# A four-batch transformer decoder with an expert layer: expert blocks written out instead of looped, and its preparation joined to the stage

**Profile.** How to read it: one execution, slowest core, us unless ns; L and a number is a source line. 1 busy time by engine, 2 the same in 40 slices (tenths; PEclk the granted TensorE clock), 3 DMA queues, 4 the chain that set the end, 5 groups by cost and what they waited for, 6 DMA issues and landing times. The chain is left out here.

```text
span 1902.1 us, 33234 instructions
## 1 busy us (share of the span) xinstructions
PE 1574.2 (83%) x10671; PEld 1007.5 (53%) x10700; DVE 1171.8 (62%) x2890; ACT 805.3 (42%) x1600; POOL 562.6 (30%) x647
## 2 busy tenths in 40 slices
PE   4699797977998979699989796998878808999995
PEld 3243486443435854434368534443764407888884
DVE  6776455547754654488456546873445456878775
ACT  3266443332665334246653351566333443333331
POOL 4111055110112451001124410011240044777775
PEclk9799998987999989789999897999988958999997
DMA  6532114222512052243121422430214242434343
GB/s 202 93 50 64 33 28 147 70 76 39 68 45 45 16 156 65 76 56 46 46 50 35 153 48 74 64 57 24 37 35 145 100 91 46 68 62 65 62 64 50
DMA packets 111909, 130.84 MB, mean 69 GB/s; under 512 B 39654, under 2 KB 92798, under 8 KB 110230
## 3 DMA queue, kind: packets, MB, share of 16 engines
q1 hardware_dynamic: 86726, 80.35, 19.3%
q0 software_dynamic: 25040, 48.67, 11.7%
HBM read 81.45 MB, written 45.61 MB: 67 GB/s over the span
## 5 line engine op out<-in xcount | busy, mean ns | idle before, releaser
L1033 ACT ACTIVATE probs<-psa 128x512 f32<-128x512 f32 (+3 forms) x928 | 427.7, 516 | 396.2 <-PE psa L1387 237.5
L1174 DVE TENSOR_REDUCE negp<-psd 128x1 f32<-128x512 f32 (+3 forms) x768 | 384.3, 552 | 127.1 <-PE psd L1378 95.8
L1376 PE MATMUL psd<-ks,qs 96*128 96x512 bf16 (+3 forms) x768 | 267.4, 362 | 38.6 <-PEq L412 17.7
L1384 PE MATMUL psa<-qs,ks 98*128 98x512 bf16 (+3 forms) x768 | 251.8, 342 | 18.2 <-DMA qs<-mrow 12.3
L1323 PE MATMUL psv<-probs,v 128*32 128x512 f32 (+4 forms) x2048 | 236.2, 536 | 0.0
L852 POOL CAST mpiece<-negp 128x16 bf16<-128x16 f32 (+1 forms) x48 | 9.6, 200 | 614.7 <-DVE negp L1159 339.3
L1376 PEld LDWEIGHTS psd<-ks,qs 96*128 96x128 bf16 x768 | 76.9, 100 | 211.2 <-DVE negp L1174 136.2
L1179 DVE TENSOR_REDUCE negp<-psd 128x2 f32<-128x308 f32 x256 | 112.9, 474 | 84.2 <-PE psd L1488 82.4
L1796 POOL DMA_INDIRECT out<-y_out,table x72 | 115.2, 1600 | 69.4 <-DVE t L1865 51.4
L1384 PEld LDWEIGHTS psa<-qs,ks 98*128 98x128 bf16 x768 | 75.8, 100 | 90.3 <-ACT probs L1033 35.9
L1378 PE MATMUL psd<-hide_q,identb 128*128 128x128 bf16 x512 | 120.3, 238 | 0.0
(11 more groups left out here) (286 smaller groups left out, 3767.8 us busy)
## 6 DMA issues: line engine op xcount, KB each, us to landing
qs<-xq_pieces SPq DMA_DIRECT2D x192, 64.0 KB, 3.0
ks<-qk_pieces SPq DMA_DIRECT2D x78, 128.0 KB, 4.2
qs<-qk_pieces SPq DMA_DIRECT2D x156, 64.0 KB, 5.4
qk_pieces<-piece POOLq DMA_DIRECT2D x24, 384.0 KB, 3.9
w_raw<-w SPq DMA_DIRECT2D x16, 512.0 KB, 5.1
xq_pieces<-piece POOLq DMA_DIRECT2D x16, 384.0 KB, 3.2
y<-x SPq DMA_DIRECT2D x4, 1024.0 KB, 5.6
xr<-x SPq DMA_DIRECT2D x4, 1024.0 KB, 5.7
```

The costliest lines, as they stand in the source:

```text
L1033: nc.scalar.activation(probs[:, n % PR, off:], psa[:, n % NA, off:], ACT.Exp, scale=D ** -0.5).then_inc(exp_done, 1)
L1174: nc.vector.tensor_reduce(negp[:, slot_, a // CH, at:at + 1], psd[:, u % ND, 0:b - a], AX.X, ALU.max, negate=True).then_inc(d_free, 1)
L1376: last = nc.tensor.matmul(bank[:, 0:bnd - a], qs[0:KS, i // TPC, h, i % TPC * P:(i % TPC + 1) * P], ks[0:KS, h, a:bnd], start=True, stop=n ...
L1384: last = nc.tensor.matmul(bank[:, off:], ks[0:KSM, h, j * P:(j + 1) * P], qs[0:KSM, c, h, off:], start=True, stop=not diag)
```

**Starting point.**

- median of 3 runs: 1905.14 us (1901.35 to 1908.61)
- profiled execution: 1903.83 us, span 1902.1 us
- PE / DVE / ACT / POOL busy over the span: 83% / 62% / 42% / 30%
- expert stage, 1678 to 1727 us (one turn of the loop): PE busy: 47.68 of 49.00 us, granted clock 1.00
- the same, 1579 to 1629 us (the 12 blocks written out): PE busy: 49.57 of 50.00 us, granted clock 0.95
- mean granted TensorE clock, whole span: 0.901
- last matmuls of the expert stage begin: 1878.4 us

**Reference program.**

```python
def layer(x, ctx, mask):                                   # B=4, T=1024, C=256, H=16
    x = x + self_attention_and_mlp(layernorm(x))             # attention, then gelu MLP 256 -> 1024 -> 256
    x = x + cross_attention(ctx, layernorm(x), mask)         # 154 keys, K and V from ctx
    xt = layernorm(x).reshape(-1, 256)                       # 4096 tokens
    ew, ei = jax.lax.top_k(xt @ gate_w, 2)                   # 8 experts, two for each token
    ew = softmax(ew)
    mask = ei[None, :, :] == jnp.arange(8)[:, None, None]
    wE = jnp.sum(ew[None, :, :] * mask, axis=-1)
    h = gelu(jnp.einsum('td,edf->etf', xt, w1) + b1[:, None, :])         # 256 -> 512
    o = jnp.einsum('etf,efd->etd', h, w2) + b2[:, None, :]               # 512 -> 256
    y = _layernorm(xt[None, :, :] + o, ln_g[:, None, :], ln_b[:, None, :])
    return x + jnp.einsum('et,etd->td', wE, y).reshape(x.shape)
```

**Modification.** The expert stage's 72 blocks are written out on every engine; no hardware loop is left in it. The preparation is no block of its own any more: each engine does its part at the start of the stage's block, and waits there for what it needs (the moved biases and map; SyncE alone for the landed scatters), and the meeting of the engines and the clearing of semaphores between the two go. The signal slots_sent now comes from a GpSimd memset behind the scatters, and VectorE makes 12 of the 16 low parts of the weights behind it, then two x_low, then the other four; TensorE starts on 8 low parts and waits for all 16 ahead of the first down product. In each batch's middle stage y3's first transposes go ahead of the first half of the second MLP product pair, its norm_scale goes between the halves of hidden_low, and the two products for context values go behind the transposes of y2, with their copies behind VectorE's low_parts.

```diff
@@ -208,7 +208,7 @@
 
 def middle(more):
 
-    own = [(("mlp", 1, 0), 1), (("y3T", 0), KC), (("mlp", 1, 1), 1), (("xq", 0), KC)]
+    own = [(("y3T", 0), KC), (("mlp", 1, 0), 1), (("mlp", 1, 1), 1), (("xq", 0), KC)]
     if not more:
         return own + [(("y3T", 1), KC), (("xq", 1), KC)]
     own += [(("y1T", 0), KC), (("v", 0), TPC // 2), (("y3T", 1), KC)] + products(0, 1) + [(("xq", 1), KC), (("y1T", 1), KC)] + products(1, 2)
@@ -217,8 +217,8 @@
 
 def stages(more):
 
-    return ([("attn", banks(SELF))] + chunks("oT", KC) + chunks("proj", TPC // 2) + [("ctx", 2 * KC)]
-            + chunks("y2T", KC) + [(("mlp", 0), TPC // 2)] + middle(more)
+    return ([("attn", banks(SELF))] + chunks("oT", KC) + chunks("proj", TPC // 2) + [("ctx", KC)]
+            + [(("y2T", 0), KC), (("ctx_v", 0), 1), (("y2T", 1), KC), (("ctx_v", 1), 1)] + [(("mlp", 0), TPC // 2)] + middle(more)
             + [("xattn", banks(CROSS))] + chunks("xoT", KC) + chunks("xproj", TPC // 2) + chunks("y4T", KC) + [("gate", 1), ("rank", 1)])
...
@@ -1193,15 +1193,16 @@
                     left_by_one(dve, k, rest2[:, k], psd[:, u % ND, 0:S2], piece2[:, 0, k], xk_p1)
                 nc.vector.memset(heads_of(v2[:])[:, :, :, D], 1.0).then_inc(v2_ones, 1)
                 nc.vector.memset(v2[:, :, H * VH:], 1.0).then_inc(v2_ones, 1)
-                for kt in range(2):
-                    u = FIRST["ctx"] + KC + kt
+
+                def context_values(kt):
+                    u = FIRST["ctx_v", kt]
                     dve.wait_ge(d_full, u + 1)
                     nc.vector.tensor_copy(heads_of(v2[:])[:, kt, :, 0:D], by_head(psd[:, u % ND, 0:C])).then_inc(v2_ready, 1)
                     dve.wait_ge(v2_ready, kt + 1)
                     dve.sem_inc(d_free, 1)
 
-                def hidden_low(c):
-                    for f in range(FC):
+                def hidden_low(c, fs=range(FC)):
+                    for f in fs:
                         n = c * FC + f
                         dve.wait_ge(hid_hi, n + 1)
                         nc.vector.tensor_tensor(hidT[1][:, f, :], hid[:, n % 3, :], hidT[0][:, f, :].bitcast(F32),
@@ -1209,9 +1210,11 @@
 
 
                 low_parts(dve, FIRST["y2T", 0], group("y2T", 0), actT, 0)
+                context_values(0)
                 norm_scale(dve, NORMS["y2", 1], res, tok, 1)
                 hidden_low(0)
                 low_parts(dve, FIRST["y2T", 1], group("y2T", 1), actT, 1)
+                context_values(1)
                 if more:
                     dve.wait_ge(x_in, 16)
                     norm_sums(dve, NORMS["y0"], y0)
@@ -1219,13 +1222,14 @@
                 dve.wait_ge(xa_in, (b + 1) * (NCH * 16))
                 add_to_residual(dve, FIRST["mlp", 0], 0)
                 norm_sums(dve, NORMS["y3", 0], res, 0)
-                hidden_low(1)
+                hidden_low(1, range(FC // 2))
                 norm_scale(dve, NORMS["y3", 0], res, tok, 0)
+                hidden_low(1, range(FC // 2, FC))
                 if more:
                     dve.wait_ge(ln_done, NORMS["y0"] + 1)
                     norm_sums(dve, NORMS["y1"], y0)
+                low_parts(dve, FIRST["y3T", 0], group("y3T", 0), actT, 0)
                 add_pair(dve, FIRST["mlp", 1, 0], 1, 0)
-                low_parts(dve, FIRST["y3T", 0], group("y3T", 0), actT, 0)
                 if more:
                     norm_scale(dve, NORMS["y1"], y0, y1)
                 add_pair(dve, FIRST["mlp", 1, 1], 1, 1)
@@ -1405,15 +1409,17 @@
                     for k in range(KC):
                         last = nc.tensor.matmul(bank[:, 0:S2], xwk_s[:, k, kk * P:(kk + 1) * P], ctx_s[:, k, 0:S2], start=k == 0, stop=k == KC - 1)
                     last.then_inc(d_full, 1)
-                bank = claim(pe, FIRST["ctx"] + KC)
-                for k in range(KC):
-                    last = nc.tensor.matmul(bank[:, 0:C], ctx_s[:, k, 0:P], xwv_s[:, k, :], start=k == 0, stop=k == KC - 1)
-                last.then_inc(d_full, 1)
-                bank = claim(pe, FIRST["ctx"] + KC + 1)
-                for k in range(KC):
-                    for r in range(Q4):
-                        last = nc.tensor.matmul(bank[r * QW:(r + 1) * QW, 0:C], ctx_s[:, k, P:S2W], xwv_s[:, k, :], start=k == 0, stop=k == KC - 1)
-                last.then_inc(d_full, 1)
+
+                def context_values(kt):
+                    bank = claim(pe, FIRST["ctx_v", kt])
+                    for k in range(KC):
+                        if kt == 0:
+                            last = nc.tensor.matmul(bank[:, 0:C], ctx_s[:, k, 0:P], xwv_s[:, k, :], start=k == 0, stop=k == KC - 1)
+                        else:
+                            for r in range(Q4):
+                                last = nc.tensor.matmul(bank[r * QW:(r + 1) * QW, 0:C], ctx_s[:, k, P:S2W], xwv_s[:, k, :],
+                                                        start=k == 0, stop=k == KC - 1)
+                    last.then_inc(d_full, 1)
 
                 def down_pair(u, n):
                     bank = claim(pe, u)
@@ -1428,6 +1434,7 @@
                 for c in range(NCH):
                     pe.wait_ge(ln_done, NORMS["y2", c] + 1)
                     turn(pe, FIRST["y2T", c], tok, c)
+                    context_values(c)
                     if c:
                         pe.wait_ge(hidT_ready, FC)
                         for n in range(TPC // 2):
@@ -1448,10 +1455,10 @@
                             last = mm3(bank, cols(xwq_s, k, slice(kk * P, (kk + 1) * P)), cols(actT, k, cut(c)), k == 0, k == KC - 1)
                         last.then_inc(d_full, 1)
 
+                pe.wait_ge(ln_done, NORMS["y3", 0] + 1)
+                turn(pe, FIRST["y3T", 0], tok, 0)
                 pe.wait_ge(hidT_ready, NCH * FC)
                 down_pair(FIRST["mlp", 1, 0], 0)
-                pe.wait_ge(ln_done, NORMS["y3", 0] + 1)
-                turn(pe, FIRST["y3T", 0], tok, 0)
                 down_pair(FIRST["mlp", 1, 1], 1)
...
@@ -1591,11 +1599,11 @@
         k = slice(n, n + 1) if isinstance(i, int) else bass.ds(i * U + n, 1)
         return engine.value_load(block_map[0:1, row, k], min_val=0, max_val=most)
 
-    LOWS_FIRST = range(E)
-
     def low_of_expert(dve, n):
 
         w, e = EXPERT_LOADS[n]
+        if n >= E:
+            dve.wait_ge(raw_hi, n - E + 1)
         nc.vector.tensor_tensor(expert_lo[w][:, e, :], expert_raw[w][:, e, :], expert_hi[w][:, e, :].bitcast(F32), ALU.subtract).then_inc(expert_low, 1)
 
...
-    pre = [raw_hi, b_in, b_hi, b_lo, b_moved, fills, cleared_b, tab_in0, m_step, first_ready, map_ready, slots_sent]
-    with nc.Block() as block:
-        @block.sync
-        def _(sp):
...
-            sp.wait_ge(map_ready, 1)
-            for row in range(3):
-                sp.dma_start(block_map[0:1, row, :], map_i[0:M, row:row + 1]).then_inc(b_moved, 16)
-            sp.wait_ge(b_moved, 7 * 16)
-            sp.wait_ge(tab_in0, 32)
...
-            scatter(range(NT))
-            pool.sem_inc(slots_sent, 1)
-            pool.wait_ge(slots_out, (B + 1) * SCATTERS * 16)
...
-            dve.wait_ge(slots_sent, 1)
-            for n in LOWS_FIRST:
-                low_of_expert(dve, n)
-
-    nc.all_engine_barrier(sems_to_clear=range(min(s.num for s in pre), max(s.num for s in pre) + 1))
+    def prepare_sync(sp):
...
+        sp.wait_ge(map_ready, 1)
+        for row in range(3):
+            sp.dma_start(block_map[0:1, row, :], map_i[0:M, row:row + 1]).then_inc(b_moved, 16)
+        sp.wait_ge(b_moved, 7 * 16)
+        sp.wait_ge(tab_in0, 32)
+
+    def prepare_gpsimd(pool):
+        nc.gpsimd.iota(first[:], pattern=[[0, 1]], base=0, channel_multiplier=P,
+                       allow_small_or_imprecise_dtypes=True).then_inc(first_ready, 1)
+        nc.gpsimd.iota(chain_i[:], pattern=[[0, 1]], base=1, channel_multiplier=1).then_inc(first_ready, 1)
+        scatter(range(NT))
+        nc.gpsimd.memset(sent[:], 0.0).then_inc(slots_sent, 1)
+
+    def prepare_scalar(act):
...
+        for n, (w, e) in enumerate(EXPERT_LOADS[E:]):
+            if E + n >= len(EARLY):
+                act.wait_ge(raw_in[E + n - len(EARLY)], 16)
+            nc.scalar.copy(expert_hi[w][:, e, :], expert_raw[w][:, e, :]).then_inc(raw_hi, 1)
+
+    def prepare_vector(dve):
...
+        nc.vector.tensor_copy(map_i[:], map_f[:]).then_inc(map_ready, 1)
+        dve.wait_ge(slots_sent, 1)
+        for n in range(E + E // 2):
+            low_of_expert(dve, n)
...
@@ -1728,11 +1728,8 @@
 
     def loop(engine, step):
 
-        for s in range(U):
+        for s in range(BLOCKS):
             step(0, s)
-        with engine.Fori(1, BLOCKS // U) as i:
-            for s in range(U):
-                step(i, s)
 
     def wait(engine, semaphore, i, n, times=1):
 
@@ -1769,12 +1766,15 @@
     with nc.Block() as block:
         @block.sync
         def _(sp):
+            prepare_sync(sp)
+
             def step(i, s):
                 wait_landed(sp, i, s + AHEAD - U)
```

(129 more changed lines are left out.)

1 line of the change is left out of this document (added).

**Forecast.** The prediction took PE's work plus its gaps to bound the expert stage and watched PE in all three places; 6 + 6 + 10 = 22 us saved gave 1883 us, between 1873 and 1895.

**Outcome.** The edit saved 1.3% of the run time.

| | before | after |
|---|---|---|
| median, us | 1905.10 (1901.35 to 1908.61, 4 runs) | 1880.23 (1879.37 to 1882.47, 4 runs) |
| ratio of the times | | 0.9868, 95% interval 0.9836 to 0.9899 |
| profiled execution / span, us | 1903.8 / 1902.1 | 1882.5 / 1880.7 |
| PE / DVE / ACT / POOL busy over the span | 83% / 62% / 42% / 30% | 84% / 62% / 43% / 30% |

What follows compares the result with a forecast made beforehand.

Steps and rivals of the forecast that it cites:

- the loop's: Expert stage's loop turns: PE's gaps there vanish, five turns at about 1.2 us, 6 us saved.
- the entry: Start of the expert stage: scatters end 3.6 us earlier, low parts fill DVE's idle time, shorter meeting; 6 us saved.
- the middle stage: Each batch's middle stage: transposes fill PE's hidT_lo waits, part of the bank wait only moves; 2.5 us a batch, 10 us.
- the stage's length is PE's work plus PE's gaps, the blocks themselves stay as long as they are: Expert stage: PE, busy 47.68 of 49 us, sets its length, so written-out blocks save only the turns' 6 us.
- The way to the other side: Expert stage: fetching longer code costs PE 1.2 us every second block, 43 us against 22 saved, 1926 us; slower 0.03.

**Why the prediction came out: the sum held, two of its three terms did not.**

The prediction was 22 us less, 1883 us; measured were 24.9 us less, 1880.2 us, in the range. The direction and the size were right. Of the three terms the loop's was half of what came (6 us for 11.5), the entry's was double (6 for 2.9), and the middle stage's was near (10 for 11.4). That the sum came so close is partly luck, as the first two errors offset each other.

**Main cause.** Two changes gave nearly all of it, the written-out blocks 11.5 us and the new order of the middle stage 11.4 us; the entry gave 2.9, 25.8 us together against 24.9 measured. The blocks gave it in another way than predicted, so they come first. The 60 blocks that had been in the loop take 238.0 us instead of 249.4. How long they take with each engine in the loop or out of it (the ratio is to the kernel before, run beside each):

| in the loop | the 60 blocks, us | more than written out | whole kernel, median us | ratio |
|---|---|---|---|---|
| none | 238.0 | | 1880.2 | 0.9868 |
| TensorE alone | 243.7 | 5.7 | 1884.7 | 0.9909 |
| VectorE alone | 247.4 | 9.5 | 1889.5 | 0.9899 |
| all five engines | 250.2 | 12.2 | 1888.4 | 0.9928 |

Three more kernels with the blocks written out took 237.8 to 238.3 us, so these differences stand clear; the times of the whole kernel are less sharp (1884 to 1892 us with VectorE alone in the loop, 1884 to 1895 us with all engines). Two things are in the gain. With TensorE alone in the loop all that came back stood at five turns of about 1.2 us, where TensorE waits for nothing that the profile shows. VectorE's share is in every block. Its block is one train of short instructions in fixed order, up to xT_lo (the low part of the next tokens), and TensorE's up product, the first of a block, mostly begins 0.14 us after xT_lo ends. In the loop VectorE idles 0.25 to 0.34 us ahead of scaling t (the sum to be normalised), written out 0.18 us, and 0.1 us more ahead of y_out (the block's result) in every second block; so a block takes 4.0 to 4.2 us instead of 3.92. The instructions themselves take the same time. That the time goes to the register work between them (block numbers and counts made from the loop's register) is likely from the edit but not shown: no run took out a single register instruction, or kept the loop without them.

**The step that failed: "the stage's length is PE's work plus PE's gaps, the blocks themselves stay as long as they are".** It rested on TensorE's busy time, 47.68 of 49 us, and gave 6 us (five turns of 1.2) where the written-out blocks gave 11.5. The turn's price was right. The blocks did not stay as they were. TensorE's busy time could not show it: with VectorE alone looped, TensorE was busy for 48.59 of 49 us and did 312 matmuls in them; written out it was busy for 48.81 and did 324. The trace before had it: the idle time ahead of t with "issue", and an up product that begins 0.14 us behind xT_lo in 57 of 70 blocks.

**The entry, taken for 6 us, gave 2.9.** The prediction let the last scatter move 3.6 us forward because VectorE's low parts come behind the scatters; it moved 4.0 us within the stage. It then let the first gather follow. But the gather waits for the scatters' landing, and that came 31.5 us after the preparation began, before the change 30.6 us. With the two 1 MB loads of the norm tables moved behind it, it came after 25.7 us: these loads held the landing. The Trainium skill's page "DMA: Bandwidth & Descriptors", section "Queues, rings and completion order", says that each DMA engine takes turns between the rings of its queues, a packet at a time; the landing at 31.5 us beside the loads against 25.7 us without them agrees. What was left of the term is the meeting of the engines, from the landing to the first table fetch 3.3 us before and 1.1 us after, 2.2 us where 3 were taken. The first gather, beside low parts before and behind them now, took 0.99 us instead of 1.92, and from its end to the first transpose of h it was 0.7 us less.

**Nor would an earlier landing alone have been enough.** With the tables late, the first gather took 6.13 us beside VectorE's twelve low parts, and the kernel 1879.9 us. With eight low parts ahead as well it took 1.41 us, and TensorE's first transpose came 4 us earlier after the preparation's begin; whether that kernel's 1876.2 us are faster than 1880.2 the intervals don't tell. The change put these low parts into VectorE's idle time, and there they would stand in GpSimd's way as soon as the landing comes earlier. The Trainium skill's page "SBUF — State Buffer", section "Who interferes with whom", says that a VectorE instruction with two inputs in SBUF contends with a GpSimd instruction that reads SBUF; the low parts are such subtractions, the gather reads its indices there, and the 6.13 us beside them against 1.41 agree. How much it costs is open, as gathers beside the same subtractions took 1.92 to 1.96 us in the kernel before.

**The middle stage, taken for 10 us (2.5 a batch), gave 11.4 (2.9 a batch)** when its order alone was put back, and the kernel then took 1892.0 us instead of 1880.2. Between the traces before and after it was 2.9, 2.9, 2.8 and 4.4 us, and 1.3 us of the last are that execution's. The waits for hidT_lo (low parts of the MLP's hidden layer) fell from 15.8 to 5.1 us and the bank wait at the context values went from 8.9 us to nothing. As the prediction said, a part only moved: the wait for tok (the normalised tokens) grew from 21.8 to 34.4 us.

**The way to the other side** was a gap of 1.2 us at every second block from fetching the longer code. It did not come: in 71 written-out blocks TensorE's step from one instruction to the next was over its median by more than 0.3 us six times, by 0.3 to 0.9 us each. The prediction took the code for six times as long; as twelve blocks were written out and twelve stood in the loop's body, it is three times.

**What to carry to other kernels.**

When a pipeline of engines is near 100% busy on one of them, don't take that engine for the limiter: count its instructions in a stretch, and look for the engine whose last instruction of a block always ends just before the first one is released. For an engine that takes many short instructions in order, the time between them is part of the cost, and a hardware loop added to it here (0.07 to 0.16 us ahead of one instruction of VectorE, 0.1 us ahead of another in every second block); written-out code gained twice, at the turn and in each block. Compare two kernels only after the steps with different granted clocks have been set apart. When a step is moved forward, follow it to its landing and to the engines that share a port or a DMA queue with what is moved into its place.

**What was not expected of the hardware.**

- A loop's turn is not a fixed price. With 12 blocks in the body TensorE stood for about 1.2 us at each of the five turns; with 24 blocks entering the loop cost 1.1 us, but at the jump back several engines stood (TensorE 3.8 us, VectorE 2.4 us), TensorE's granted clock was then 0.51 for the next 5 us (its lower level, 1.2 GHz), and it cost 7.3 us. Why the longer body costs that much was not tested.
- The gate of the last batch had TensorE at a granted clock of 0.84 before the change and 0.50 after, with the same instructions:

```profile
1518.00:1523.00 5.00, 4.55 (x37) 4.33 (x35) 2.31 (x6) 4.61 (x6) 0.00 (x0) 0.84 0.28 99
```

```profile
1510.00:1518.00 8.00, 7.67 (x37) 7.58 (x36) 1.90 (x4) 7.50 (x9) 0.00 (x0) 0.50 0.19 67
```

  The 32 gate products, the same in both kernels, took 3.5 us from first to last in the one and 6.6 us in the other. Of the 36 gates in the nine traces of this study 30 took 6.6 us and six 3.5 to 3.9 us, and kernels with the same code ahead of the gate show both. So the 3.1 us belong to the execution. So do the 1.4 us of the expert stage's first step, which TensorE did at a granted clock of 0.62 before and 1.00 after: in a kernel with the same written-out blocks it had 0.63 there, and the step took 6.2 us again instead of 4.8.
- The same code for the four batches took up to 11 us less in one execution than in another (the first high part of the last batch's cross-attention output at 1483.8 us with the loop put back, against 1494.7 us in the changed kernel). A difference of a few microseconds in a kernel of this length is read stage by stage in the traces rather than from the medians.
